# Sixteen experts in two groups of eight, two to each 32-partition tile

**Profiler page.** One profiled execution on the slowest core, in us unless ns is written; L12 is line 12 of the kernel. 1 busy time (PEld: TensorE's weight loads), 2 busy tenths in 40 slices (PEclk: granted clock), 3 DMA queues, 4 the chain that ended last, 5 costly groups with the idle time before them and its releaser, 6 DMA issues.

```text
span 180.6 us, 4826 instructions
## 1 busy us (share of the span) xinstructions
PE 171.7 (95%) x1512; PEld 130.6 (72%) x1512; DVE 134.2 (74%) x398; ACT 117.1 (65%) x296; POOL 138.4 (77%) x276
## 2 busy tenths in 40 slices
PE   6889999999999999999999999899999999999993
PEld 5737778767877687778778866523785789899992
DVE  3958998857885896478857676686639999998641
ACT  2345477887779877686676777257415759667671
POOL 3787998999999988989956990536208686979963
PEclk9999999999999999999999999999999999999999
DMA  4818996999999610000000000000000001001324
GB/s 127 244 23 289 378 315 174 350 320 383 287 380 289 155 59 5 2 5 0 0 4 0 0 5 0 2 4 0 4 0 0 4 0 34 29 31 34 116 97 141
DMA packets 20956, 19.37 MB, mean 107 GB/s; under 512 B 1433, under 2 KB 16354, under 8 KB 20930
## 3 DMA queue, kind: packets, MB, share of 16 engines
q1 hardware_dynamic: 20066, 18.39, 32.8%
q10 hardware_dynamic: 864, 0.66, 1.1%
HBM read 16.95 MB, written 2.10 MB: 105 GB/s over the span
## 4 chain that ended last, share of the span: by engine, by line
PE 61%; POOL 19%; DVE 9%; issue 7%; ACT 2%; POOLq 1%; DVEq 0%
PE ps L1241 15%; POOL Wgs L515 7%; PE ps L1316 6%; POOL W2s L524 4%; PE ps L1297 4%; PE ps L1274 4%; PE ps L1251 4%; PE ps L1408 3%; PE ps L1354 3%; PE ps L1264 3%; PE ps L1287 2%; PE ps L1343 2%; DVE Wgs L1068 2%; PE ps L1308 2%; PE ps L1427 2%
## 5 line engine op out<-in xcount | busy, mean ns | idle before, releaser
L1241 PE MATMUL ps<-Wproj,xnT 128*128 128x512 f32 x64 | 29.9, 593 | 0.0
L515 POOL TENSOR_TENSOR Wgs<-Wgs,W2s 128x256 f32<-128x256 f32 x30 | 17.8, 619 | 5.7 <-DVE W2s L1081 5.7
L598 ACT ACTIVATE pr<-ps,nmax 128x256 f32<-128x256 f32 x32 | 14.9, 471 | 5.0 <-DVE nmax L963 4.6
L924 DVE TENSOR_REDUCE ss<-sq 128x64 f32<-128x512 f32 x16 | 10.9, 679 | 8.3 <-ACT sq L605 8.2
L1241 PEld LDWEIGHTS ps<-Wproj,xnT 128*128 128x128 f32 x64 | 11.0, 191 | 8.2 <-issue 8.1
L1316 PE MATMUL ps<-XN2T,Ad 128*128 128x256 f32 x64 | 16.6, 382 | 0.0
L1526 PE MATMUL ps<-W1s,W2s 128*128 128x128 f32 x120 | 15.2, 275 | 0.0
L458 POOL TENSOR_SCALAR xn<-X,nm,rs 128x127 f32<-128x127 f32 x30 | 13.8, 469 | 1.5
L1526 PEld LDWEIGHTS ps<-W1s,W2s 128*128 128x128 f32 x120 | 14.5, 192 | 0.2
L424 POOL TENSOR_SCALAR xn<-X,nm,rs 128x127 f32<-128x127 f32 x30 | 13.5, 463 | 0.5 <-POOL sel L378 0.2
L918 DVE TENSOR_TENSOR X<-ps,X 128x256 f32<-128x256 f32 x16 | 6.7, 420 | 9.4 <-PE ps L1251 9.4
(11 more groups left out here) (207 smaller groups left out, 498.5 us busy)
## 6 DMA issues: line engine op xcount, KB each, us to landing
W1s<-in_L_ffn_e_W_dram SPq DMA_DIRECT2D x4, 1024.0 KB, 7.9
Wgs<-in_L_ffn_e_Wg_dram SPq DMA_DIRECT2D x4, 1024.0 KB, 8.5
W2s<-in_L_ffn_e_W_dram SPq DMA_DIRECT2D x16, 256.0 KB, 8.5
out_dram<-W2s SPq DMA_DIRECT2D x15, 128.0 KB, 1.7
X<-in_L_attn_x_dram SPq DMA_DIRECT2D x3, 512.0 KB, 7.1
hbias<-in_L_ffn_e_bg_dram SPq DMA_DIRECT2D x8, 64.0 KB, 2.2
X<-in_L_attn_x_dram ACTq DMA_DIRECT2D x2, 128.0 KB, 2.4
X<-in_L_attn_x_dram ACTq DMA_DIRECT2D x1, 256.0 KB, 3.6
```

The costliest lines, as they stand in the source:

```text
L515: last = pool.tensor_tensor(heads(at[:, k, j * HS:(j + 1) * HS], S), heads(ep[:, k, j * HS:(j + 1) * HS], S), over(rsm[:, k, j * H:(j + 1) ...
L598: last = sc.activation(pr[:, k, hf, :], ps[:, 4, hf * NT:(hf + 1) * NT], ACT.Exp, bias=nmax[:, k, hf:hf + 1], accum_out=psm[:, b, hf:hf + 1])
L924: ve.tensor_reduce(ss[:, k, :].rearrange("p (j h) -> p j h", j=2), sq[:, k].rearrange("p j (h d) -> p j h d", d=DH), AX.X, ALU.add).then_i ...
L1241: last = pe.matmul(banks(b)[:, j, :], xnT[:, k, j * P:(j + 1) * P], Wproj[:, :], start=True, stop=True)
```

**Old kernel.**

| what | value |
|---|---|
| median of 3 runs | 182.98 us (182.77 to 183.29) |
| span of the profiled execution | 180.6 us |
| TensorE busy, whole span | 171.7 us (95%) |
| VectorE, ScalarE, GpSimd busy | 134.2, 117.1, 138.4 us |
| from 117.2 to 129.5 us: TensorE, VectorE, ScalarE, GpSimd busy | 11.80, 8.76, 7.61, 5.84 of 12.30 us |
| from 129.5 to 134.6 us: the same | 5.05, 2.17, 0.60, 0.00 of 5.10 us |

**Reference program.**

```python
o = q + _mha(q, x, x, d_Wq, ...)
os = o.reshape(Bx, E, S, D)              # 16 experts, one slot each
h = _layernorm(os, e_ln_g[...], e_ln_b[...])
u = silu(einsum('besd,edf->besf', h, e_W1) + e_b1[...])
g = silu(einsum('besd,edf->besf', h, e_Wg) + e_bg[...])
y = einsum('besf,efd->besd', u * g, e_W2) + e_b2[...]
o = o + y.reshape(Bx, NS, D)
out = _mha(x, o, o, c_Wq, ...)           # tokens attend to the slots
```

**Patch.** Two experts now share a 32-partition tile, 16 rows each, and the groups are two of eight. The left operand of an expert stays 32 columns wide: 16 columns hold its rows and 16 are zero, so the two experts of a tile are accumulated into the same partitions one after the other. The last Wg product, its tanh, silu, product and transposes are done in two halves of 256 columns with banks of their own. The bias copies and the loads behind them are gone, the element products are all on VectorE, and GpSimd clears the unused columns of the transposed activations. The slot projection becomes two products instead of four, and the last queries follow it.

```diff
-BANK_UP = tuple((2, 5, 6, 3)[i % 4] for i in range(2 * G))
+BANK_UP = (2, 5, 6)
+BANK_LAST = (3, 4)
 BANK_TURN = 7
+BANK_TURN_LAST = (7, 2)
+ET = S // NG                     # NG = 2
+FH = F // 2
...
+        def own_halves(ap):
+            return ap.rearrange("p (k q b) -> p k q b", q=4, b=NB)[:, :, 0:4:3, :]
+        def other_halves(ap):
+            return ap.rearrange("p (k q b) -> p k q b", q=4, b=NB)[:, :, 1:3, :]
...
+            def clear_actT():
+                pool.memset(other_halves(actT[:, :, :, :].rearrange("p g c m -> p (g c m)")),
+                            0.0).then_inc(actT_zero, 1)
...
-            def set_bias(n):
...
-                ve.tensor_tensor(hT[:, slots, 0:NB], hg[:, slots, :],
-                                 over(vecT[:, SHIFT + slots.start:SHIFT + slots.stop], NB),
-                                 ALU.add).then_inc(hT_ok, 1)
+                ve.tensor_tensor(own_halves(hT[:, slots, :].rearrange("p s b -> p (s b)")),
+                                 hg[:, slots, :].rearrange("p (k j) b -> p k j b", j=2),
+                                 vecT[:, SHIFT + slots.start:SHIFT + slots.stop].rearrange("p (k j) -> p k j", j=2)
+                                 .unsqueeze(3).broadcast_to([P, ET // 2, 2, NB]), ALU.add).then_inc(hT_ok, 1)
...
             def experts_in(g, u):
...
-                for j in range(EG):
-                    last = pe.matmul(ps[j * Q:(j + 1) * Q, BANK_UP[2 * g + u], :], hT[:, g * EG + j, :],
-                                     w[:, g * EG + j, :], start=False, stop=True, skip_group_check=True)
+                for j in range(2):
+                    for r in range(EG):
+                        e = g * ET + 2 * r + j
+                        last = pe.matmul(ps[r * Q:(r + 1) * Q, BANK_UP[2 * g + u], :], hT[:, e, :], w[:, e, :],
+                                         start=False, stop=(j == 1), skip_group_check=True)
                 last.then_inc(up_ok, 1)
...
+            def last_experts_in(h):
+                g = NG - 1
+                for j in range(2):
+                    for r in range(EG):
+                        e = g * ET + 2 * r + j
+                        last = pe.matmul(ps[r * Q:(r + 1) * Q, BANK_LAST[h], 0:FH], hT[:, e, :],
+                                         Wgs[:, e, h * FH:(h + 1) * FH], start=False, stop=(j == 1),
+                                         skip_group_check=True)
+                last.then_inc(up_ok, 1)
...
# the order on TensorE
-            turn_xh(0); turn_xh(1); experts_in(0, 0); experts_in(0, 1); experts_in(1, 0); turn_xh(2); hidden_bias(2, 0)
-            experts_in(1, 1); experts_in(2, 0); experts_in(2, 1); turn_act(0); experts_in(3, 0); turn_act(1)
-            experts_in(3, 1); turn_act(2); experts_out(0); experts_out(1); turn_act(3); turn_slots(0); experts_out(2)
-            experts_out(3); turn_slots(1); slot_keys(0); turn_slots(2); slot_keys(1); slot_keys(2); slot_values_out(0)
-            slot_values_out(1); slot_values_out(2); scores2(0); scores2(1); key_weights(0); scores2(2); scores2(3)
+            hidden_bias(1, 1); turn_xh(0); turn_xh(1); experts_in(0, 0); experts_in(0, 1); experts_in(1, 0)
+            turn_act(0); last_experts_in(0); last_experts_in(1); experts_out(0); turn_act_half(0); turn_act_half(1)
+            turn_slots(0); experts_out(1); slot_keys(0); turn_slots(1); slot_keys(1); slot_values_out(0)
+            slot_values_out(1); scores2(0); scores2(1); key_weights(0); scores2(2); scores2(3)
...
# the order on GpSimd
-            out_bias(10); out_bias(11); out_bias(12); slot_rstd(0); slot_rstd(1); slot_rstd(2); out_bias(13)
-            products(0); products(1); out_bias(14); products(2); out_bias(15); spread_keys(1); pack_keys(0)
+            out_bias(10); out_bias(11); out_bias(12); slot_rstd(0); slot_rstd(1); clear_actT(); out_bias(13)
+            out_bias(14); out_bias(15); spread_keys(1); pack_keys(0)
```

More of the change, by code:

```diff
@@ L22 @@
 EG = 4
-G = S // EG
+NG = 2
 Q = P // EG
@@ L61 @@
 BANK_Q = tuple(3 + 3 * (b % 2) for b in range(QUERIES2))
-BANK_UP = tuple((2, 5, 6, 3)[i % 4] for i in range(2 * G))
+BANK_UP = (2, 5, 6)
+BANK_LAST = (3, 4)
 BANK_TURN = 7
[L66 to L71, removed]
+BANK_TURN_LAST = (7, 2)
+ET = S // NG
+FH = F // 2
+BANK_OUT = (5, 4)
 BANK_K, BANK_V = 6, 5
@@ L115, in build @@
         d_bo_all = sb("d_bo_all", P, P)
-        slotr = sb("slotr", P, G, P)
+        slotr = sb("slotr", P, NG, P)
         R8 = sb("R8", DH, DH)
@@ L128, in build @@
         selS = sb("selS", P, S)
[L129 to L132, removed]
+        rep3 = sb("rep3", 3 * Q, NG, P, dtype=BF16)
+        epsT = sb("epsT", P, 4)
+        mhalf = sb("mhalf", P, 4)
+        minus = sb("minus", P, 4)
         Wt = sb("Wt", P, 3, P)
@@ L179, in build @@
         pvs = sb("pvs", P, 4, S)
[L180 to L185, removed]
+        aoT = sb("aoT", P, S, NB)
+        st3 = sb("st3", P, NG, 6)
+        mv3 = sb("mv3", P, NG, 2)
+        ve3 = sb("ve3", P, NG)
+        rs3 = sb("rs3", P, NG)
         xh = xn[:, 0:2, :, :].rearrange("p k j d -> p (k j) d")
@@ L193, in build @@
         act = pvr[:, :, :].rearrange("p n m -> p (n m)").rearrange("p (k f) -> p k f", k=2)
-        actT = prT[:, :, :, :].rearrange("p k j m -> p k (j m)").rearrange("p k (c m) -> p k c m", c=FC)
+        actT = sb("actT", P, NG, FC, ET * Q)
         o2 = xn2[:, :, :, :].rearrange("p k j d -> p (k j) d")
@@ L225, in build @@
         w_slots, w_rest, e_in, slots_in, slots_set = (sem(n) for n in ("w_slots", "w_rest", "e_in", "slots_in", "slots_set"))
-        h_in, bias_set = sem("h_in"), sem("bias_set")
         f_in, parts_act, parts_pool = sem("f_in"), sem("parts_act"), sem("parts_pool")
         pool_own, ident_ok, ones_ok, head8_ok = (sem(n) for n in ("pool_own", "ident_ok", "ones_ok", "head8_ok"))
-        masks_ok, rows_ok, rep3_ok, post_masks_ok = (sem(n) for n in ("masks_ok", "rows_ok", "rep3_ok", "post_masks_ok"))
-        hT_zero = sem("hT_zero")
+        masks_ok, rep3_ok, post_masks_ok = (sem(n) for n in ("masks_ok", "rep3_ok", "post_masks_ok"))
+        hT_zero, actT_zero = sem("hT_zero"), sem("actT_zero")
         su_pe, su_act, su_dve = sem("su_pe"), sem("su_act"), sem("su_dve")
@@ L281, in slots_at @@
         def slots_at(g):
-            return ps[:, PLACE[g][0], PLACE[g][1]:PLACE[g][1] + P]
+            return ps[:, g, 0:P]
+        def own_halves(ap):
+            return ap.rearrange("p (k q b) -> p k q b", q=4, b=NB)[:, :, 0:4:3, :]
+        def other_halves(ap):
+            return ap.rearrange("p (k q b) -> p k q b", q=4, b=NB)[:, :, 1:3, :]
         def rows(b):
@@ L326, in _ @@
             load_experts(12)
-            for j in range(EG):
[L328 to L334, removed]
+            for j in range(ET):
+                sp.dma_start(slotr[j * NB:(j + 1) * NB, :, :], slot.rearrange("o (g j) d -> j (o g) d", j=ET)[j]
+                             .unsqueeze(0).broadcast_to([NB, NG, P])).then_inc(slots_in, 16)
             for b in range(NB - 1):
@@ L471, in clear_hT @@
                 wait(pool, mbp_ok, NB)
-                pool.memset(hT[:, :, :], 0.0).then_inc(hT_zero, 1)
+                pool.memset(other_halves(hT[:, :, :].rearrange("p s b -> p (s b)")), 0.0).then_inc(hT_zero, 1)
+            def clear_actT():
+                pool.memset(other_halves(actT[:, :, :, :].rearrange("p g c m -> p (g c m)")),
+                            0.0).then_inc(actT_zero, 1)
             def slot_rstd(n):
-                groups = slice(*UNITS[n])
+                groups = slice(n, n + 1)
                 pool.wait_ge(mv3_ok, n + 1)
@@ L479, in slot_rstd @@
                 pool.tensor_tensor(rs3[:, groups], ve3[:, groups], mhalf[:, groups], ALU.pow).then_inc(rs3_ok, 1)
[L481 to L485, removed]
             def spread_keys(b):
@@ L527, in _ @@
             scale_features(0); scale_features(1); add_bias(0); add_bias(1); apply1(5); add_bias(2); rstd2(0); apply2(0)
-            scale_features(2); slot_rows(); out_bias(0); rstd1(7); rstd2(1); apply2(1); rstd2(2); apply2(2)
+            scale_features(2); out_bias(0); rstd1(7); rstd2(1); apply2(1); rstd2(2); apply2(2)
             scale_features(3); apply1(6); out_bias(1); add_bias(3); scale_features(4); add_bias(4); apply1(7); rstd1(9)
@@ L648, in tanh, with tanh_half, act_columns_half @@
             def tanh(g, u):
-                if g >= 2:
-                    sc.wait_ge(sg_ok, 2 * (g - 2) + u + 1)
                 sc.wait_ge(up_ok, 2 * g + u + 1)
-                sc.activation(th[g % 2][:, u, :], ps[:, BANK_UP[2 * g + u], :], ACT.Tanh, scale=0.5).then_inc(th_ok, 1)
+                sc.activation(th[g][:, u, :], ps[:, BANK_UP[2 * g + u], :], ACT.Tanh, scale=0.5).then_inc(th_ok, 1)
+            def tanh_half(h):
+                g, half = NG - 1, slice(h * FH, (h + 1) * FH)
+                sc.wait_ge(up_ok, 2 * NG + h)
+                sc.activation(th[g][:, 1, half], ps[:, BANK_LAST[h], 0:FH], ACT.Tanh, scale=0.5).then_inc(th_ok, 1)
```

(159 more changed lines are left out.)

24 lines of the change are left out of this document (5 added, 19 removed).

**Outcome.** The edit saved 0.87% of the run time.

The changed kernel took 181.20 us (180.36 to 181.89, 6 runs) against 182.68 us (182.46 to 183.29, 6 runs): a ratio of 0.9913, 95% interval 0.9888 to 0.9939. That is 1.5 us faster. Timed again beside other kernels it took 181.38 us against 182.71 us, ratio 0.993 (0.990 to 0.996). The profiled execution took 181.89 us and spans 180.2 us.

The account below looks back on a forecast made before the run. It took the unoverlapped chain led through TensorE, first expert product to first keys (16.9 us), as the bound. First keys 2.7 us earlier, less 0.3 us for GpSimd, gave 180.5 us, range 179.6 to 181.7.

Parts of the forecast that it names:

- tanh, silu and product halved along with the transposes: Between the weight products: tanh (0.60 us), silu (0.69 us), product, transposes and copies run in two groups, not four.
- the late normalization: Third slot normalization, to go: its hT step took 1.27 us beside GpSimd and held TensorE until 122.02 us.
- The products did not shrink: Expert stage: eight experts cost the 1.92 us of two groups of four, eight output products 1.89 us.
- The feared loss of overlap among the four column groups: Second four experts accumulating into just-written partitions: four units of eight cost 1.3 us more each, about 185.5 us; slower 0.04.
- The stretch was forecast at 14.2 us: First expert product at 117.2 us to first keys near 131.4 us, 2.7 us earlier than before.
- The allowance for GpSimd: First hT step, beside GpSimd's clearing and residual additions, can stretch from 0.22 toward 1.27 us; 0.3 us taken off.
- The tail moved along: After the first key tile: what follows hangs on the first keys and moves along with them.

Follow-up runs that it names:

- The second traces of the two kernels: The changed kernel and the kernel before, each run once more with nothing altered, for second profiles: 181.38 us and 183.10 us.

**Why the prediction was right in direction and range, and where a term missed.**

- **Main cause of the 1.5 us (182.68 to 181.20 us).** The stretch from the first expert product to the first keys, the row in which VectorE writes the first key tile, is a single row of work led by TensorE. It went from 16.90 to 14.70 us mainly because fewer transposes stand between the weight products: on the chain of the profile their sets fell from 2.40 to 1.04 us, and a pair of slot transposes of 0.36 us left it. With the last product left in one piece the stretch took 15.62 us, so the two halves bring 0.9 us and the rest of the change, two groups instead of four, 1.3 us. With two spare sets of transposes added it took 16.16 us, each set standing on the chain at 0.58 or 0.59 us, and the kernel took 182.77 us, ratio 1.0001 to the kernel before. That shows that TensorE has no slack in this stretch and what a set costs. Not shown apart from the grouping are two parts of the same change: the element products went from GpSimd (1.28 us each) to VectorE (0.70 us, on the chain), and the bias copies went.
- **The elementwise steps hardly fell, against the forecast.** It had tanh, silu and product halved along with the transposes. That is so in count, but the kernel before hid those of most of its groups behind products: the time that its chain spent on them and on the late normalization was 2.91 us, and after the change 2.67 us. The weight products on the chain are 0.4 us shorter, and the end of the stretch is 0.1 us longer.
- **The products did not shrink, as forecast.** Two products of eight experts took 3.67 us back to back, the forecast had 3.6, and the two output products 1.75 and 1.95 us, forecast 1.9 each. The feared loss of overlap among the four column groups did not come; the 1.3 us for each product of eight that the forecast put on it stand in no run, and its 185.5 us for that case leave out the 0.3 us that it takes off elsewhere. The Trainium skill, TensorEngine Tiling (Array Packing), section Key Properties, says that different tiles can load weights and multiply in parallel; the trace agrees, with 512 columns for eight experts in about 1.84 us, no longer than two groups of four took before (1.92 us), where one product of that size on the whole array takes 0.93 us (29.9 us for 32 in the same trace).
- **The stretch was forecast at 14.2 us and took 14.70.** The misses are small: the first output product begins 8.31 us after the first expert product (forecast 8.0), the second one ends after 12.95 us (forecast 12.6), and copy, transpose, bias and keys take 1.75 us (forecast 1.6). Only the first output product was shorter than forecast, 1.75 against 1.9 us. So 2.2 us were won, not 2.7.
- **The allowance for GpSimd was put on the wrong step.** The forecast took 0.3 us off its gain because GpSimd might stretch the first hT step, in which VectorE writes the normalized slots for the expert products. That step took 0.29 us in both groups. The collision came earlier, in a step that the forecast did not look at: clearing half of hT instead of all shortened GpSimd's clearing from 0.52 to 0.30 us, its next residual addition began sooner, and VectorE's last token normalization beside it took 1.02 us instead of 0.60. The chain runs through it, so 0.4 us of the gain were lost before the stage began. With the whole of hT cleared again the step took 0.60 us, the shortest span fell by 0.4 us, and the kernel took 180.86 us. That the 0.3 us taken off are near the 0.4 us lost is luck.
- **The tail moved along, as forecast.** First keys were 1.29 us earlier in the first traces of the two kernels, and the last store was issued 1.23 us earlier.
- **Why 181.2 and not 180.5.** The second traces of the two kernels add up: 2.2 us shorter in the stage, 0.1 us shorter from the slot outputs to the first product, 0.4 us lost to the normalization and 0.1 us to a load of bias rows that ScalarE waited for make 1.83 us at the first keys, against 2.4 forecast. The shortest spans, 180.5 and 178.6 us, differ by 1.9 us, but the timed medians by only 1.5 and 1.3 us, because the changed kernel's runs spread more: 6 of 14 spans lie within 0.5 us of the shortest, before 43 of 50. One long run is explained, which waited 0.60 us for a load (0.17 us in the other trace) and whose last store landed 0.8 us later; the cause of the others, and whether the change makes them likelier, stays open. The forecast also started from 182.98 us, the median of three runs, where six gave 182.68 us: of its 2.4 us only 1.5 came, and 0.3 us of that miss do not show in the time, which is luck too. Its own sum, 182.98 less 2.4, gives 180.6 us and not 180.5.
- **A stall removed alone was worth nothing.** In the kernel before TensorE waited for a late hT step of 1.27 us. With that step moved early it took 0.29 us, yet the kernel took 182.82 us, ratio 1.0018 (0.9998 to 1.0039), because TensorE then waited for the bank that the first silu frees, and later for a product of GpSimd.

**What to carry to other kernels.**

When one engine's row of work sets a stage, count what stands between its large products: filling tiles so that fewer rounds are needed removes whole sets of small steps while the products cost the same, and splitting the last round lets its elementwise steps run under the next product. A stall in such a row is worth only what the next wait behind it allows. And making an idle engine's step shorter is not free: look at what it starts next, and at which step of a neighbour that will run beside it.

**What the runs showed of the hardware that was not expected.**

Several VectorE steps that met a running GpSimd instruction were long and ended shortly after it, and one of these instructions was a mere clearing. The last token normalization is two VectorE instructions that overlap a little, each a tensor_scalar from SBUF to SBUF of 128 by 127 elements. The instructions of that line (durations ns, shortest, median and longest; first and last start) and the second one's row in the chain, in the changed kernel and then in the run with the whole of hT cleared:

```profile
L794 DVE TENSOR_SCALAR xn<-X,nm,rs x2: 347/551/755, 106.6 to 106.8; 128x127 f32<-128x127 f32 x2
...
106.84 0.77 DVE xn L794
```

```profile
L794 DVE TENSOR_SCALAR xn<-X,nm,rs x2: 340/432/523, 105.9 to 106.2; 128x127 f32<-128x127 f32 x2
...
106.15 0.35 DVE xn L794
```

In the changed kernel the first took 347 ns beside a clearing of 0.30 us; the second began just behind GpSimd's addition, took 755 ns and ended 0.09 us after it. With the whole of hT cleared it was the first that was long: 523 ns, to 0.08 us after the end of the clearing of 0.52 us; the second began 0.15 us ahead of the addition and took 340 ns. In the kernel before, an hT step of 1.27 us ended 0.15 us after a GpSimd product of 1.28 us; with GpSimd idle it took 0.29 us. Not every step beside an addition is stretched: the second hT step of the changed kernel took 0.29 us where GpSimd went from one addition to the next. The Trainium skill, GPSIMD Engine Reference, section Specifications, says that GpSimd shares its SBUF interfaces with VectorE and contends with VectorE instructions in a 2-port mode or with two SBUF inputs. The trace of the kernel before agrees for its hT step, which has two SBUF inputs; which mode the normalization ran in no trace shows.

Executions of one kernel also differ by the landing of single transfers: in the two traces of the changed kernel the last store was down 2.3 and 3.06 us after its issue.
